# Latent projection: key and value weights multiplied through on the chip, uncentred keys, bound rows sent straight to the first two stacks

## The chip, the cores and the metric

One core of one Trainium2 chip runs the whole layer in one launch. The metric is the device time in microseconds of one execution. The profile shows one profiled execution: its span runs from the first to the last instruction, and the execution's own time is a little longer than the span.

## The reference

Two blocks follow each other, each with a residual and a layer norm. The first is attention over 2 batches of 1024 tokens of width 128, with 16 heads of width 8, whose keys and values go through a latent of width 32. The second routes each token to 2 of 32 experts. The change touches only the start of the first:

```
q      = x @ Wq + bq
latent = x @ Wl + bl                  # width 32
k      = latent @ Wk + bk
v      = latent @ Wv + bv
scores = q k^T * 8 ** -0.5            # 16 heads of 8
out    = softmax(scores) v @ Wo + bo
x      = layernorm(x + out)           # then the expert block, and a second layer norm
```

## The kernel before

Everything is in float32 but the scores. For these, q and k of a batch are each split into three bfloat16 parts. The parts are stored to device memory and read back as "stacks": for four heads at a time, 72 rows of part products of q and of k (tiles `qst` and `kst`), so that one bfloat16 matmul over the stack's rows gives the float32 score. A further row of the q stack, row 72 (`PROD`), multiplies a row of -1 in the k stack: it takes a bound of the row's scores off before the exponential, so that no pass for row maxima is needed. The bound of a query is its length times the longest key of its head (`bound`, L718). If the largest bound times the scale is over `SAFE`, a flag is set (L877) and every engine runs `row_maxima` (L276, L414, L902), a loop over 32 heads that finds true maxima.

Order at the start. SP issues the input loads one after another (L235 to L245). TensorE repeats matmuls on zeros (`keep_warm`, L368), then multiplies: latent of batch 0 (L382), q of batch 0 (L386), the same of batch 1, keys from the latent (L390), values from the latent (L396, with the bias as a 33rd row), and squared lengths (L405). ScalarE takes latents, q parts and keys out of PSUM (L694 to L703), with a running sum of the keys; VectorE makes the mean key of each batch (`key_mean`, L844), which ScalarE takes off as it makes the first key part and the squares (L706, L707). ScalarE and VectorE share the making of parts 1 and 2 (L709 to L715, L859 to L864); VectorE also takes the values out (L840). At the end of this VectorE makes the largest lengths (L868 to L872), ScalarE the bounds, and TensorE and VectorE the flag.

SP's queue sets the order of transfers. `store_parts(0)` (L251) stores each part as it comes, q once and k in up to two slots; then SP waits for all these stores and issues the six product loads of unit 0 (L262: heads 0 to 3 of batch 0). ScalarE's queue stores the bounds to device memory (L722). SP waits for the flag and the stored bounds, then issues the load of unit 0's bound rows (L274), unit 1's six product loads, its bound rows, and, when the flag is not set, `store_parts(1)` for the second batch, whose parts VectorE makes at L885 to L900. Inputs for later, zeros and the first eight groups of expert weights follow in the same queue.

Attention then runs over 16 half units. Scores (L446) of three 128-key units go to PSUM, ScalarE takes the exponential (L735), TensorE weighs the values (L467); the two engines take turns in two sets of banks. The first scores wait for unit 0's stack semaphore to show all its transfers (L441): `pe.wait_ge(stacks_in[u], 112 * it + 112)`, that is seven transfers of 16. POOL copies values to `vst` (L1254) once all four value pieces are there. Router and experts come behind attention and are not touched.

Of the kernel before, what the change touches and what calls it, by code (L numbers as in the profile page):

```python
# [12 lines left out]
F32 = mybir.dt.float32  # L13
# [7 lines left out]
P = 128  # L21
# [16 lines left out]
SAFE = 60.0  # L38
# [19 lines left out]
LENGTH_BANK, GATE_BANK = 2, 0  # L58
WARM = 8, 18, 8, 10, 14, 14, 26, 20, 3
# [38 lines left out]
def build(nc, x, xT, Wq, bq, Wl, bl, Wk, bk, Wv, bv, Wo, bo, r1T, r1b, r2T, wgroups, consts, out):  # L98
    ctx = ExitStack()
    with ctx:  # L100
# [20 lines left out]
        wq_s, wl_s = sb("wq_s", [P, D]), sb("wl_s", [P, LAT])  # L121
        wk_s, wv_s = sb("wk_s", [LAT, D]), sb("wv_s", [LAT + 1, D])
        bq_s, bl_s, bk_s = sb("bq_s", [P, 1]), sb("bl_s", [LAT, 1]), sb("bk_s", [P, 1])
        wo_s, bo_s = sb("wo_s", [P, D]), sb("bo_s", [P, D])
        r1x_s, r1s_s, r2_s = sb("r1x_s", [P, HID]), sb("r1s_s", [NST, HID]), sb("r2_s", [HID, E])
        ksum, kneg = sb("ksum", [P, B, 2]), sb("kneg", [P, B])

# [36 lines left out]
        with ExitStack() as region:  # L164
            xT_s = sb("xT_s", [P, T], F32, region)
            lat_s = [sb(f"lat_s{b}", [LAT + 1, S], F32, region) for b in range(B)]
# [43 lines left out]
        names = ("consts_in x_in latent_in xT_in wqkv_in bias_in wo_in router_in lat_one "  # L210
                 "q_ps lat_ps k_ps v_ps lat_ready k_f_ready k_mean v_ready q_f_ready "
                 "q_rest k_rest q_parts_ready k_parts_ready q_stored k_stored "
                 "q_sq_ready k_sq_ready heads_ready lengths_ps bound_step bound_ready gate_ready gate_ps flag_ready bound_stored "
# [20 lines left out]
        def _(sp):  # L234
            sp.dma_start(wl_s[:, :], Wl).then_inc(s["latent_in"], 16)  # L235
            sp.dma_start(xT_s[:, 0:S], xT[:, 0:S]).then_inc(s["latent_in"], 16)
            sp.dma_start(wq_s[:, :], Wq).then_inc(s["wqkv_in"], 16)
            sp.dma_start(xT_s[:, S:T], xT[:, S:T]).then_inc(s["xT_in"], 16)
            sp.dma_start(wk_s[:, :], Wk).then_inc(s["wqkv_in"], 16)
            sp.dma_start(wv_s[0:LAT, :], Wv).then_inc(s["wqkv_in"], 16)  # L240
            sp.dma_start(wv_s[LAT:LAT + 1, :], bv.rearrange("(a n) -> a n", a=1)).then_inc(s["wqkv_in"], 16)
            sp.dma_start(bl_s[:, :], bl.rearrange("(n a) -> n a", a=1)).then_inc(s["bias_in"], 16)
            sp.dma_start(bq_s[:, :], bq.rearrange("(n a) -> n a", a=1)).then_inc(s["bias_in"], 16)
            sp.dma_start(bk_s[:, :], bk.rearrange("(n a) -> n a", a=1)).then_inc(s["bias_in"], 16)
            sp.dma_start(cst[:, :], consts).then_inc(s["consts_in"], 16)  # L245
# [25 lines left out]

            def load_shift(it, u):
                sg = shift_d[bass.ds((it * 2 + u) * HPG, HPG)].rearrange("h r t -> r h t")
                sp.dma_start(qst[u][PROD:PROD + NSPLIT, :, :], sg).then_inc(stacks_in[u], 16)  # L274
# [21 lines left out]
            sp.wait_ge(s["zero_stored"], 16)  # L296
            sp.wait_ge(s["bound_stored"], 16 * B)
            with sp.If_ne(over, 0):
                store_parts(1)
                sp.wait_ge(s["q_stored"], 16 * 3 * B)  # L300
                sp.wait_ge(s["k_stored"], 16 * 5 * B)
                row_maxima()
            load_shift(0, 0)
            load_products(0, 1, stacks_in[1])
            load_shift(0, 1)
            with sp.If_eq(over, 0):
                store_parts(1)
                sp.wait_ge(s["q_stored"], 16 * 3 * B)
                sp.wait_ge(s["k_stored"], 16 * 5 * B)
            sp.dma_start(xres[:, :, :], x.rearrange("(n p) d -> p n d", p=P)).then_inc(s["x_in"], 16)  # L310
# [51 lines left out]
        def _(pe):  # L362
# [13 lines left out]
            q_bank, k_bank = (0, 6), (2, 4)  # L376
            pe.wait_ge(s["latent_in"], 32)
            for b in range(B):
                if b:
                    pe.wait_ge(s["xT_in"], 16)  # L380
                for c in range(2):
                    pe.matmul(PS[0:LAT, k_bank[b] + c, :], wl_s[:, :], cols(b, c), start=True, stop=True).then_inc(s["lat_ps"], 1)  # L382
                if b == 0:
                    pe.wait_ge(s["wqkv_in"], 16 * 4)
                for c in range(2):
                    pe.matmul(PS[:, q_bank[b] + c, :], wq_s[:, :], cols(b, c), start=True, stop=True).then_inc(s["q_ps"], 1)  # L386
            for b in range(B):
                for c in range(2):
                    pe.wait_ge(s["lat_ready"], 2 * b + c + 1)
                    pe.matmul(PS[:, k_bank[b] + c, :], wk_s[:, :], lat_s[b][0:LAT, c * 512:(c + 1) * 512],  # L390
                              start=True, stop=True).then_inc(s["k_ps"], 1)
            pe.wait_ge(s["lat_one"], 2)
            for b in range(B):
                pe.wait_ge(s["q_f_ready" if b else "q_rest"], 1)
                for n in range(BT):
                    pe.matmul(PS[:, q_bank[b] + n // 4, (n % 4) * P:(n % 4 + 1) * P], lat_s[b][:, n * P:(n + 1) * P],  # L396
# [961 lines left out]
```

## Time and profile before

| | us |
|---|---|
| runs shown | 454.79, 463.82, 465.93 (median 463.82) |
| profiled execution, its own time | 454.16 |
| its span, first to last instruction | 452.4 |
| PE busy | 379.6 (84%) |
| ACT busy | 300.3 (66%) |
| DVE busy | 161.8 (36%) |
| POOL busy | 86.3 (19%) |

PE is TensorE, ACT ScalarE, DVE VectorE, POOL GpSimd, SP the engine that issues most transfers; a q behind an engine (SPq) is its instruction queue. Of a span in three pieces, 0 to 40.27 us lies before the first score matmul, attention follows, and router, experts and the last norm close it. "Granted clock" is the share of TensorE's full clock: 1.00 is 2.4 GHz, 0.50 is 1.2 GHz.

### The profile page before, as it was taken

Reading aid. Unit: us, or ns where it says so; the run is one execution under the profiler, and the core shown is the slowest. Engines: PE = TensorE matmul, PEld = TensorE weight load, DVE = VectorE, ACT = ScalarE, POOL = GpSimd, SP = SyncE. Lnnn points to the kernel's source line nnn. Section 1 sums busy time; section 2 is a strip of 40 time slices with the busy share of each in tenths; the row PEclk is TensorE's granted clock in tenths of the full one; section 3 lists DMA queues with packets and bytes.
Section 4 is the critical chain, followed back from the end, with each engine's and each line's share of the span. In section 5 each row is a group of like instructions: output and inputs, shape, how many; then the busy total and the mean of one; then the engine's idle time right before and its main releaser. Section 6 shows DMA issues by size and latency. Waiting matters only on the chain.

```text
span 452.4 us, 9631 instructions
## 1 busy us (share of the span) xinstructions
PE 379.6 (84%) x3942; PEld 179.4 (40%) x3942; DVE 161.8 (36%) x441; ACT 300.3 (66%) x319; POOL 86.3 (19%) x77
## 2 busy tenths in 40 slices
PE   8985999999999989999999999989138699999400
PEld 2631333333333333333343333443013399999400
DVE  4484011001101110111037668467988333333163
ACT  3643999999999999999999999746000022222136
POOL 9300040000000000000001112020700365753402
PEclk9757999999999999999999999995659999999855
DMA  4259589935000540004231000000000079950063
GB/s 140 70 167 178 188 265 414 348 68 107 0 0 0 107 102 4 0 0 92 60 62 33 17 3 25 2 23 0 0 1 0 16 61 271 325 158 6 18 186 93
DMA packets 26244, 40.83 MB, mean 90 GB/s; under 512 B 3233, under 2 KB 15980, under 8 KB 26216
## 3 DMA queue, kind: packets, MB, share of 16 engines
q1 hardware_dynamic: 24872, 38.66, 29.3%
q0 software_dynamic: 1280, 1.72, 3.3%
q8 instruction: 19, 0.31, 0.3%
q10 hardware_dynamic: 64, 0.07, 0.1%
q14 instruction: 9, 0.07, 0.1%
HBM read 31.45 MB, written 9.90 MB: 91 GB/s over the span
## 4 chain that ended last, share of the span: by engine, by line
PE 46%; ACT 23%; issue 17%; DVE 7%; DMA 5%; ACTq 1%; SPq 0%; POOL 0%; POOLq 0%; DVEq 0%
ACT probs L735 19%; PE PS L446 14%; PE PS L467 11%; PE PS L631 6%; PE PS L653 3%; PE PS L636 2%; DMA shift_d<-bound 1%; PE PS L498 1%; DMA rt<-routed_d 1%; DVE xres L1202 1%; PE PS L648 1%; DMA xT_s<-in_xT 1%; ACT xres L800 1%; PE PS L382 1%; PE PS L390 1%
## 5 line engine op out<-in xcount | busy, mean ns | idle before, releaser
L735 ACT ACTIVATE probs<-PS 128x1536 f32<-128x1536 f32 (+1 forms) x176 | 236.1, 1417 | 15.1 <-PE PS L446 12.8
L446 PE MATMUL PS<-qst,kst 96*32 96x512 bf16 x2048 | 143.5, 385 | 14.9 <-ACT probs L735 9.4
L467 PE MATMUL PS<-probs,vst 128*32 128x512 f32 x1024 | 133.0, 596 | 0.3 <-ACT probs L735 0.3
L446 PEld LDWEIGHTS PS<-qst,kst 96*32 96x32 bf16 x2048 | 48.0, 96 | 138.5 <-ACT probs L735 84.3
L931 DVE STREAM_TRANSPOSE o_rows<-PS 128x512 f32<-128x512 f32 x16 | 11.5, 716 | 180.1 <-PE PS L467 180.1
L789 ACT ACTIVATE sil<-PS 128x320 f32<-128x320 f32 (+1 forms) x32 | 11.8, 370 | 75.6 <-PE PS L631 73.2
L467 PEld LDWEIGHTS PS<-probs,vst 128*32 128x32 f32 x1024 | 30.8, 111 | 27.8 <-ACT probs L735 1.6
L1254 POOL COPY vst<-v_s 128x256 f32<-128x256 f32 x8 | 3.2, 399 | 169.0 <-PE PS L467 134.0
L371 PE MATMUL PS<-zero 128*128 128x512 bf16 x103 | 32.3, 483 | 1.4 <-DVE zero L815 1.4
L631 PE MATMUL PS<-xg,ring 128*128 128x80 f32 x256 | 31.3, 275 | 0.4 <-DVE xg L1171 0.4
L631 PEld LDWEIGHTS PS<-xg,ring 128*128 128x128 f32 x256 | 29.9, 192 | 1.0 <-issue 1.0
L1307 POOL DMA_INDIRECT xrow<-x_d,gidx x20 | 20.5, 1025 | 35.7 <-issue 35.4
L1186 DVE SCALAR_TENSOR_TENSOR hact<-sil,PS 128x320 f32<-128x320 f32 (+1 forms) x32 | 12.3, 404 | 37.5 <-ACT sil L789 37.5
L1313 POOL DMA_INDIRECT routed_d<-yrow,sidx x20 | 19.9, 997 | 25.1 <-DVE yrow L1176 22.6
L371 PEld LDWEIGHTS PS<-zero 128*128 128x128 bf16 x103 | 11.9, 119 | 18.5 <-issue 10.8
L1270 POOL TENSOR_TENSOR lrstd<-lss,power 128x4 f32<-128x4 f32 x8 | 8.2, 1022 | 56.2 <-DVE lss L985 41.5
L653 PE MATMUL PS<-hact,ring 128*128 128x80 f32 x128 | 16.2, 270 | 0.0
L783 ACT ACTIVATE yT<-PS 128x160 f32<-128x160 f32 x16 | 4.9, 303 | 16.8 <-PE PS L653 16.8
L653 PEld LDWEIGHTS PS<-hact,ring 128*128 128x128 f32 x128 | 15.9, 192 | 0.0
L806 ACT ACTIVATE sq<-xres,lsum 128x128 f32<-128x128 f32 x16 | 6.2, 389 | 13.9 <-DVE lsum L1205 13.9
L564 PE MATMUL PS<-cst,segtop 128*80 128x128 f32 x1 | 0.4, 436 | 14.5 <-DVE segtop L1100 14.5
L1202 DVE SCALAR_TENSOR_TENSOR xres<-rt,w,xres 128x128 f32<-128x128 f32 x32 | 9.2, 347 | 8.7 <-DMA rt<-routed_d 8.5
(214 smaller groups left out, 353.7 us busy)
## 6 DMA issues: line engine op xcount, KB each, us to landing
ring<-in_wgroups SPq DMA_DIRECT2D x16, 960.0 KB, 8.4
kst<-kparts_d SPq DMA_DIRECT2D x24, 192.0 KB
qst<-qparts_d SPq DMA_DIRECT2D x24, 192.0 KB
kparts_d<-k_parts SPq DMA_DIRECT2D x10, 256.0 KB, 4.6
routed_d<-zero SPq DMA_DIRECT2D x8, 256.0 KB, 2.9
rt<-routed_d SPq DMA_DIRECT2D x8, 256.0 KB, 4.8
qparts_d<-q_parts SPq DMA_DIRECT2D x6, 256.0 KB, 5.8
xT_s<-in_xT SPq DMA_DIRECT2D x2, 512.0 KB, 4.7
```

The costliest lines, as they stand in the source:

```text
L371: pe.matmul(PS[:, bank, :], idle[:, 0:P], idle[:, P:P + 512], start=True, stop=True)
L446: mm = pe.matmul(PS[strip, 3 * (g % 2) + k % GU, :], kst[u][:, hd, c * P + 32 * j:c * P + 32 * j + 32], qst[u][:, hd, ih * QH:(ih + 1) * Q ...
L467: mm = pe.matmul(PS[32 * hd:32 * hd + 32, 6 + u, :], vst[u][:, c, hd, :], probs[:, of % ERING, k % GU, :], start=(c == 0), stop=(c == BT - 1),
L631: mm = pe.matmul(PS[:, 4 * par + 1 + e, c * CAP:(c + 1) * CAP], w[:, o:o + P], xg[:, tokens + e * CAP:tokens + (e + 1) * CAP], start=True, ...
L653: mm = pe.matmul(PS[:, 4 * par, 256 + e * CAP:256 + (e + 1) * CAP], w[:, o:o + D], hact[:, par, e, c * CAP:(c + 1) * CAP], start=False, st ...
L735: act.activation(probs[:, g % ERING, 0:n, :], PS[:, 3 * (g % 2):3 * (g % 2) + n, :], ACT.Exp, scale=SCALE).then_inc(s["exp_done"], 1)
L789: act.activation(sil[:, par, blocks, :], PS[:, 4 * par + 1 + blocks.start:4 * par + 1 + blocks.stop, 0:2 * CAP], ACT.Silu).then_inc(s["sil ...
L931: dve.transpose(o_rows[:, u, :], PS[:, 6 + u, :]).then_inc(s["norm_done"], 1)
L1186: dve.scalar_tensor_tensor(hact[:, par, blocks, :], sil[:, par, blocks, :], factor, PS[:, 4 * par + 1 + blocks.start:4 * par + 1 + blocks. ...
L1202: dve.scalar_tensor_tensor(xres[:, n, :], rt[:, k, n, :], w2[:, n, k:k + 1], xres[:, n, :], ALU.mult, ALU.add, accum_out=lsum[:, n:n + 1] ...
L1307: pool.indirect_dma_start(xrow[:, c % XRING, :], None, x1_d, bass.IndirectOffsetOnAxis(ap=gidx[:, c:c + 1], axis=0), bounds_check=T - 1, o ...
L1313: pool.indirect_dma_start(routed_d, bass.IndirectOffsetOnAxis(ap=sidx[:, c:c + 1], axis=0), yrow[:, c, :], None, bounds_check=2 * T - 1, o ...
```

## The change

The weights `Wl Wk` and `Wl Wv` are multiplied on the chip, so keys and values come straight from x; their biases become `bl Wk + bk` and `bl Wv + bv`. The latent itself, the mean of keys and its subtraction are gone. The limit `SAFE` goes from 60 to 35. The bound rows of units 0 and 1 go from the `bound` tile to the stack's row 72 by transfers of one head each (two from ScalarE's queue, two and four from SP's); later units still read them from device memory. Input loads are cut anew and spread over SP's and ScalarE's queues. The first warming goes from 8 to 12 matmuls, that ahead of attention from 18 to 6.

```diff
-SAFE = 60.0
+SAFE = 35.0
-WARM = 8, 18, 8, 10, 14, 14, 26, 20, 3
+WARM = 12, 6, 8, 10, 14, 14, 26, 20, 3
 # SP
-            sp.dma_start(wl_s[:, :], Wl).then_inc(s["latent_in"], 16)
-            sp.dma_start(xT_s[:, 0:S], xT[:, 0:S]).then_inc(s["latent_in"], 16)
...
+            sp.dma_start(xT_s[:, 0:512], xT[:, 0:512]).then_inc(s["xT_in0"], 16)
+            sp.dma_start(cst[:, C_ID:C_ID + P], consts[:, C_ID:C_ID + P]).then_inc(s["ident_in"], 16)
+            sp.dma_start(wq_s[:, :], Wq).then_inc(s["wq_in"], 16)
+            sp.dma_start(xT_s[:, 512:S], xT[:, 512:S]).then_inc(s["xT_in1"], 16)
+            sp.dma_start(xT_s[:, S:T], xT[:, S:T]).then_inc(s["xT_in2"], 16)
+            sp.dma_start(bv_s[:, :], bv.rearrange("(a n) -> a n", a=1).broadcast_to([P, D])).then_inc(s["bv_in"], 16)
+            sp.dma_start(cst[:, C_ID + P:], consts[:, C_ID + P:]).then_inc(s["consts_in"], 16)
...
+            def load_bound(u, heads):
+                for hd in heads:
+                    h = u * HPG + hd
+                    sp.dma_start(qst[u][PROD:PROD + 1, hd, :], bound[h:h + 1, :]).then_inc(stacks_in[u], 16)
...
             load_products(0, 0, stacks_in[0])
+            sp.wait_ge(s["bound_ready"], 1)
+            load_bound(0, range(2, HPG))
+            for b in range(B):
+                sp.dma_start(shift_d[b * H:(b + 1) * H, 0, :], bound[b * QUAD:b * QUAD + H, :]).then_inc(s["bound_stored"], 16)
             sp.wait_ge(s["flag_ready"], 1)
...
-            sp.wait_ge(s["bound_stored"], 16 * B)
-            load_shift(0, 0)
-            load_products(0, 1, stacks_in[1])
-            load_shift(0, 1)
             with sp.If_eq(over, 0):
+                load_products(0, 1, stacks_in[1])
+                load_bound(1, range(HPG))
                 store_parts(1)
 # TensorE
+            pe.transpose(PS[0:LAT, 3, 0:P], wl_s[:, :], ident).then_inc(s["wlT_ps"], 1)
+            pe.wait_ge(s["wlT_ready"], 1)
+            pe.wait_ge(s["latent_in"], 16 * 3)
+            pe.wait_ge(s["bl_spread"], 1)
+            pe.matmul(PS[:, 4, 0:D], wlT_s[:, :], wk_s[:, :], start=True, stop=True).then_inc(s["through_ps"], 1)
+            for first, stationary, moving in ((0, wlT_s, wv_s[:, :]), (D, bl_rows, wv_s[:, :]), (2 * D, wk_s, bl_s[:, :])):
+                mm = pe.matmul(PS[:, 5, first:first + moving.shape[1]], stationary[:, :], moving, start=True, stop=True)
+            mm.then_inc(s["through_ps"], 1)
...
+            queries(0, 0)
+            queries(0, 1)
+            pe.wait_ge(s["wlk_ready"], 1)
+            keys(0, 0)
+            keys(0, 1)
+            queries(1, 0)
+            queries(1, 1)
...
+            keys(1, 0)
+            keys(1, 1)
...
+            values(0, 0)
+            values(0, 1)
...
+            lengths(0, 0)
+            lengths(0, 1)
+            lengths(1, 1)
+            lengths(1, 0).then_inc(s["lengths_ps"], 1)
+            values(1, 0)
...
+            values(1, 1)
+            keep_warm(WARM[1], 5)
...
-                    pe.wait_ge(stacks_in[u], 112 * it + 112)
+                    pe.wait_ge(stacks_in[u], 112 * it + 160)
 # ScalarE: six small loads in its own queue first, then
+            act.activation(parts[0][:, 0, :], two(0), ACT.Identity, bias=bq_s[:, :]).then_inc(s["q_parts_ready"], 1)
+            act.activation(parts[1][:, 0, :], two(2), ACT.Identity, bias=key_bias[:, :]).then_inc(s["k_parts_ready"], 1)
             act.wait_ge(s["q_rest"], 1)
+            act.activation(q_sq[:, 0, :], two(0), ACT.Square, bias=bq_s[:, :]).then_inc(s["q_sq_ready"], 1)
             act.activation(parts[0][:, 1, :], q_f[0][:, :], ACT.Copy).then_inc(s["q_parts_ready"], 1)
             act.wait_ge(s["k_rest"], 1)
             act.activation(parts[1][:, 1, :], k_f[0][:, :], ACT.Copy).then_inc(s["k_parts_ready"], 1)
+            act.activation(k_sq[:, 0, :], two(2), ACT.Square, bias=key_bias[:, :]).then_inc(s["k_sq_ready"], 1)
+            act.activation(k_sq[:, 1, :], two(4), ACT.Square, bias=key_bias[:, :]).then_inc(s["k_sq_ready"], 1)
...
+            act.wait_ge(s["stack_set"], 4)
+            for hd in range(2):
+                act.dma_start(qst[0][PROD:PROD + 1, hd, :], bound[hd:hd + 1, :]).then_inc(stacks_in[0], 16)
 # VectorE
+            dve.wait_ge(s["wlT_ps"], 1)
+            dve.tensor_copy(wlT_s[:, :], PS[0:LAT, 3, 0:P]).then_inc(s["wlT_ready"], 1)
+            dve.tensor_copy(bl_rows[:, :], bl_s[:, 0:1].broadcast_to([LAT, P])).then_inc(s["bl_spread"], 1)
             for ih in range(2):
                 dve.memset(o_rows[:, ih, :], 1.0).then_inc(s["norm_done"], 1)
...
+            dve.wait_ge(s["through_ps"], 2)
+            dve.tensor_copy(wlk_s[:, :], PS[:, 4, 0:D]).then_inc(s["wlk_ready"], 1)
+            dve.tensor_copy(wlv_s[:, :], PS[:, 5, 0:D]).then_inc(s["wlv_ready"], 1)
+            dve.tensor_tensor(key_bias[:, :], PS[:, 5, 2 * D:2 * D + 1], bk_s[:, :], ALU.add).then_inc(s["key_bias_ready"], 1)
+            dve.tensor_tensor(value_bias[:, :], PS[:, 5, D:2 * D], bv_s[:, :], ALU.add).then_inc(s["value_bias_ready"], 1)
...
```

On VectorE the first remainder of q (L831) follows, the cast of L852, the first remainder of k (now out of PSUM), q of batch 1 (L834), part 2 of q (L862), part 2 of k (L864), k of batch 1, then the largest lengths. The four value pieces, with the bias added as they leave PSUM, now stand behind the gate's product and the flag.

## Rows read from the trace of the kernel before

**Rows 1.** The page's costliest group: busy us, mean ns of one, idle before.

```profile
L735 ACT ACTIVATE probs<-PS 128x1536 f32<-128x1536 f32 (+1 forms) x176 | 236.1, 1417 | 15.1 <-PE PS L446 12.8
```

**Rows 2.** Busy times by stage: stretch, its length, engines, clock, DMA share, GB/s.

```profile
0.00:40.27 40.27, 31.82 (x91) 14.11 (x92) 24.88 (x37) 17.54 (x24) 14.98 (x12) 0.79 0.49 130
```

**Rows 3.** The chain that ended last, 0 to 80: start us, us, what.

```profile
7.88 1.91 PE PS L386 x4
...
13.54 4.03 PE PS L390 x8
17.57 3.72 PE PS L396 x16
...
22.35 1.29 DVE k_f L859
23.67 1.06 ACT k_parts L711
...
30.84 5.32 DMA shift_d<-bound
...
36.43 3.79 DMA qst<-shift_d
...
40.27 1.28 PE PS L446 x12
```

**Rows 4.** Timeline, first 16 us: start us, us, engine, line, idle before.

```profile
1.45 3.60 PE L371 MATMUL PS<-zero 128*128 128x512 bf16 x8 [1.45 <-DVE zero L815]
...
3.81 0.48 DVE L819 MEMSET o_rows<- 128x512 f32 x1 [0.17 <-issue]
...
6.12 0.91 DVE L822 MEMSET vst<- 128x1024 f32 x1 [0.16 <-issue]
...
9.83 1.11 ACT L698 ACTIVATE q_parts<-PS,bq_s 128x1024 bf16<-128x1024 f32 x1 [0.43 <-PE PS L386]
...
12.09 1.28 DVE L831 SCALAR_TENSOR_TENSOR q_f<-PS,bq_s,q_parts 128x1024 f32<-128x1024 f32 x1 [5.05 <-ACT q_sq L699]
...
14.78 0.17 DVE L852 CAST headbf<-cst 128x32 bf16<-128x32 f32 x1
```

**Rows 5.** Timeline, 19 to 31 us.

```profile
19.61 0.69 DVE L840 COPY v_s<-PS 128x512 f32<-128x512 f32 x1 [2.90 <-PE PS L396]
...
24.75 1.18 SPq L259 DMA_DIRECT2D kparts_d<-k_parts  x2
24.75 1.23 DVE L864 TENSOR_TENSOR k_parts<-k_f,k_parts 128x1024 bf16<-128x1024 f32 x1
...
26.63 0.61 SPq L259 DMA_DIRECT2D kparts_d<-k_parts  x1
...
27.84 1.23 DVE L868 TENSOR_REDUCE longest<-PS 128x1 f32<-128x1024 f32 x1 [0.66 <-PE PS L405]
...
29.58 0.26 PE L410 MATMUL PS<-cst,gate 64*1 64x64 f32 x1 [1.78 <-DVE gate L872]
...
30.00 0.35 SPq L269 DMA_DIRECT2D kst<-kparts_d  x1
```

**Rows 6.** List of DMA issues, 0 to 80: count, KB each, us to landing.

```profile
qst<-qparts_d SPq DMA_DIRECT2D x6, 192.0 KB
...
wl_s<-in_Wl SPq DMA_DIRECT2D x1, 16.0 KB, 1.6
```

**Rows 7.** Busy times by stretch: the last three columns are clock, DMA share, GB/s.

```profile
16.70:33.60 16.90, 14.97 (x53) 8.73 (x52) 11.54 (x19) 9.66 (x12) 0.79 (x2) 0.50 0.48 139
33.80:40.50 6.70, 2.19 (x14) 0.81 (x16) 4.97 (x6) 0.00 (x0) 0.00 (x0) 1.00 0.82 158
40.60:47.30 6.70, 6.43 (x56) 1.63 (x52) 0.00 (x0) 5.49 (x4) 0.00 (x0) 0.50 1.03 219
30.00:36.00 6.00, 5.76 (x18) 2.05 (x16) 5.73 (x9) 1.67 (x2) 0.00 (x0) 0.69 0.69 151
36.00:38.00 2.00, 0.00 (x0) 0.00 (x0) 1.93 (x3) 0.00 (x0) 0.00 (x0) 1.00 0.79 156
...
47.36:56.88 9.52, 9.00 (x124) 3.00 (x117) 0.00 (x0) 8.54 (x8) 0.00 (x0) 1.00 0.49 178
```

More of the change, by code:

```diff
@@ L270, in load_products, with reload_shift @@
                     sp.dma_start(qst[u][rows, :, :], qg).then_inc(done, 16)
+            def load_bound(u, heads):
+                for hd in heads:
+                    h = u * HPG + hd
+                    sp.dma_start(qst[u][PROD:PROD + 1, hd, :], bound[h:h + 1, :]).then_inc(stacks_in[u], 16)
+            def reload_shift(u, done):
+                for hd in range(HPG):
+                    sp.dma_start(qst[u][PROD:PROD + NSPLIT, hd, :], shift_d[u * HPG + hd]).then_inc(done, 16)
             def load_shift(it, u):
@@ L387, in _ @@
[L387 to L396, printed above, removed]
-                              wv_s[:, :], start=True, stop=True).then_inc(s["v_ps"], 1)
@@ L398, in _ @@
-            pe.wait_ge(s["heads_ready"], 1)
-            pe.wait_ge(s["k_f_ready"], 2)
-            for b in range(B):
-                for first, squares, ready in ((B * QUAD, k_sq, "k_sq_ready"), (0, q_sq, "q_sq_ready")):
-                    pe.wait_ge(s[ready], b + 1)
-                    for c in range(2):
-                        mm = pe.matmul(PS[first + b * QUAD:first + (b + 1) * QUAD, LENGTH_BANK + c, :], headbf[:, :],
-                                       squares[:, b, c * 512:(c + 1) * 512], start=True, stop=True, skip_group_check=True)
@@ new lines, in _, with queries, keys, values @@
+            mm.then_inc(s["through_ps"], 1)
+            def queries(b, c):
+                pe.matmul(PS[:, (0, 6)[b] + c, :], wq_s[:, :], cols(b, c), start=True, stop=True).then_inc(s["q_ps"], 1)
+            def keys(b, c):
+                pe.matmul(PS[:, (2, 4)[b] + c, :], wlk_s[:, :], cols(b, c), start=True, stop=True).then_inc(s["k_ps"], 1)
+            def values(b, c):
+                for n in range(4 * c, 4 * c + 4):
+                    mm = pe.matmul(PS[:, (0, 6)[b] + c, (n % 4) * P:(n % 4 + 1) * P], xT_s[:, b * S + n * P:b * S + (n + 1) * P],
+                                   wlv_s[:, :], start=True, stop=True)
+                mm.then_inc(s["v_ps"], 1)
@@ new lines, in lengths @@
+            def lengths(b, which):
+                first, squares, ready = ((0, q_sq, "q_sq_ready"), (B * QUAD, k_sq, "k_sq_ready"))[which]
+                pe.wait_ge(s[ready], b + 1)
+                for c in range(2):
+                    mm = pe.matmul(PS[first + b * QUAD:first + (b + 1) * QUAD, LENGTH_BANK + c, :], headbf[:, :],
+                                   squares[:, b, c * 512:(c + 1) * 512], start=True, stop=True, skip_group_check=True)
+                return mm
+            pe.wait_ge(s["wq_in"], 16)
@@ L833, in _ @@
+            dve.wait_ge(s["consts_in"], 16)
+            dve.tensor_copy(headbf[:, :], cst[:, C_HEAD:C_HEAD + QUAD]).then_inc(s["heads_ready"], 1)
+            dve.wait_ge(s["k_parts_ready"], 1)
+            dve.wait_ge(s["key_bias_ready"], 1)
+            dve.scalar_tensor_tensor(k_f[0][:, :], two(2), key_bias[:, 0:1], parts[1][:, 0, :], ALU.add, ALU.subtract
+                                     ).then_inc(s["k_rest"], 1)
             dve.wait_ge(s["q_ps"], 4)
             dve.tensor_scalar(q_f[1][:, :], two(6), bq_s[:, 0:1], None, ALU.add).then_inc(s["q_f_ready"], 1)
-            def values(b):
-                for c in range(2):
-                    dve.wait_ge(s["v_ps"], BT * b + 4 * c + 4)
-                    dve.tensor_copy(v_s[:, b, :, 4 * c:4 * c + 4, :, :].rearrange("p g n h d -> p n g (h d)"),
-                                    PS[:, (0, 6)[b] + c, :].rearrange("p (n g hd) -> p n g hd", n=4, g=HGS)
-                                    ).then_inc(s["v_ready"], 1)
@@ L864, in _ @@
             dve.tensor_tensor(parts[1][:, 2, :], k_f[0][:, :], parts[1][:, 1, :], ALU.subtract).then_inc(s["k_parts_ready"], 1)
[L865 removed]
+            dve.wait_ge(s["k_sq_ready"], 2)
+            dve.tensor_scalar(k_f[1][:, :], two(4), key_bias[:, 0:1], None, ALU.add).then_inc(s["k_f_ready"], 1)
             dve.wait_ge(s["lengths_ps"], 1)
```

140 lines of the change are left out of this document (60 added, 80 removed).

## The prediction

> **What bounds the kernel now.** I read the page's costliest groups first, then the busy times by stage, then the chain of waits of the first 80 us, and last the timeline of that stretch, engine by engine. Attention is paced by ScalarE's exponentials: 176 of them are busy 236.1 us and wait only 15.1 us in all [rows 1]. The diff leaves that loop, the router and the experts as they are, so what can move is the time before the first score matmul, 40.27 us in which no engine is full [rows 2]. There the reader is to follow one chain [rows 3, 5]: projections on TensorE, key mean on VectorE, remainder of k (22.35), key part 1 on ScalarE (23.67), key part 2 on VectorE (24.75 to 25.98), its store (issued 26.63), the wait for that store, unit 0's product loads (first issue 30.00), scores at 40.27. The chain's own account of the last stretch is another: it runs through the bounds, stored (30.84 to 36.2) and loaded back (36.43 to 40.23), because the load of bound rows is the last of seven transfers that the scores wait for. The first question is therefore what lands just before it. Unit 0's products are six loads of 192 KB, 1.18 million bytes [rows 6]. At 151 GB/s from 30 to 36 us 0.906 million have moved; the other 0.274 at 156 GB/s take 1.76 us more: the last byte moves at 37.8 [rows 7]. The quickest landing in this stretch is 1.6 us from issue [rows 6], so the products are there at about 39.4, and the bound rows only 0.8 us later. The two paths end almost together, and the products' path is the one that sets the gain.
>
> **Part 1, the projections.** In the changed code TensorE repeats 12 warming matmuls instead of 8: at 3.60/8 = 0.45 us each it is free at 1.45 + 5.4 = 6.85 [rows 4]. A small transpose (0.26, as the gate's [rows 5]), a copy of 32 by 128 and the spreading of `bl` on VectorE (0.2 us each, between 0.17 for 32 columns and 0.69 for 512 [rows 4, 5]) bring it to 7.5. Now VectorE has its six memsets of constants ahead of the copy of the multiplied weights, which before ran while it had nothing else to do: 3.81 to 7.03, that is 3.2 us [rows 4]. So `Wl Wk` is in SBUF only at 7.5 + 3.2 + 0.25 = 11.0. TensorE meanwhile does the four small products (4 times 0.26, to 8.5) and q of the first batch (1.91, a pair of 512 columns [rows 3], to 10.4), then waits 0.6 us. Keys of the first batch take another 1.91, to 12.9. The loads hide: x's first half was there at 5.6 before, and is cut in two now.
>
> **Part 2, parts of k.** ScalarE makes key part 0 in 1.11 us [rows 4], to 14.0. VectorE takes the remainder (1.28 [rows 4]) to 15.4. ScalarE has the q squares and q part 1 ahead of key part 1: 14.0 + 3 times 1.11 = 17.4. VectorE has q of batch 1 (1.28) and part 2 of q (1.23) ahead of key part 2: 15.4 + 1.28 + 1.23 = 17.95, then 1.23 [rows 5]: 19.2, with a little for semaphores 19.25. SP has issued the two key-part-1 stores at 17.45 (1.18) and q part 2 at 18.65 (0.6) by then, so the last store is issued at 19.25 where it was 26.63 [rows 5]: 7.4 us earlier. What has gone is the second stage of the projection (the 4.03 us of L390 and the first 3.72 us of L396 [rows 3]), the key mean, and a wait behind values. The stores are the same eight transfers in the same order and spacing, so the wait for them is the same 3.37 us (26.63 to 30.00 [rows 5]): products are issued from 22.6 and end at 39.4 - 7.4 = 32.0.
>
> **Part 3, bound rows.** ScalarE's squares end at 17.4 + 3 times 1.11 = 20.7, lengths on TensorE near 21.3, the maximum at 22.6 (1.23 [rows 5]), kmax and the bounds at 23.9. SP has issued the products by 25.05 (0.4 us each), so the bounds are ready before it asks for them. Its two rows queue behind the products on the same ring, as the old transfer did; ScalarE's two go beside them. Saved is between nothing and the 0.8 us above; at the far ends, it saves the whole 3.79 us of the old load [rows 3] if the products were there much earlier than I reckon, and loses up to 0.8 if four single rows land later than one transfer of twelve. I take 0.5. The cover of the bound chain is about 8 us (23.9 against the drain of the products at 32); were it gone, every us of delay would count in full.
>
> The Trainium skill ("DMA: Bandwidth & Descriptors", section "Anatomy of one DMA") gives each transfer a fixed cost near 2 us, most of it the receipt of the last write and worst for device memory; by it, a store and a load saved would be an estimate of 4 us, not 0.5. No run here shows the products waiting for that receipt; the rates of [rows 7] say that they are still moving. It is the second rival.
>
> **Part 4, what moves under cover.** Values leave PSUM on VectorE only after the flag, four pieces of 0.69 from about 24, done near 27; POOL's copy follows, and the first weighing is due after 32: 5 us of cover. Unit 1's products go out behind the flag (near 26.5) and stream right behind unit 0's: 1.18 million bytes at 156 GB/s, 7.6 us, so 39.6, with four rows at 40. They are due 11 exponentials after the first scores, 11 times 236.1/176 = 14.8 us, at 47: 7 us of cover. The second batch's parts, x, and the expert weights keep their place behind these and their distance to the scores. The ten waits at L441 instead of seven cost no instruction. The 12 warming matmuls taken off ahead of attention cost nothing either: TensorE is idle for the products after them in both versions.
>
> **Sum.** 7.4 + 0.5 = 7.9 us, first scores at 32.4. Against the profiled execution's 454.16 that is 446.3. The runs shown have their median 9.66 us above that execution, and I have no row for the difference: it stays on both kernels, and is in the upper end of the range.
>
> **Rivals.**
> First, the projections run at the lower clock. The granted clock fell to 0.50 from 16.7 to 33.6, while TensorE was busy with the 32-row products of L390 and L396 [rows 7, 3]; the full-size products of L386 before that took 1.91 us for a pair of 512 columns, half of what a pair takes at 0.50. The changed code has small products again from 6.85 to 8.5, with waits for VectorE between. If the clock falls there, q and keys of the first batch take 3.8 us each: 8.5 + 7.6 = 16.1 instead of 12.9, and the gain shrinks by 3.2 to 4.7: 449.5. For it: a fall did come in this stretch. Against: only four such products stand there now, where L390 and L396 followed each other from 13.54.
> Second, the bound's round trip was the real limit, as the chain says. Then products were waiting, and the 3.79 us go as well: 454.16 - 7.4 - 3.79 = 443.0. For it: the chain's account. Against: the rates.
> Third, attention starts at the lower clock and stays there. Before, the clock was at 1.00 through the idle wait to 40.5 and fell with the first scores, to 47.3 [rows 7]. In that stretch 56 matmuls ran in 6.7 us, 8.4 a us; after it 124 in 9.5 us, 13.0 a us: each us at the lower level costs up to 0.36 us. If it lasts as long as the longest stretch with work, 16.9 us [rows 7], 10.2 us more cost 3.7: 450.0. The Trainium skill ("TensorE: Matmul & The Clock Gate", section "HAM oscillation — how this bites in real kernels") says that an engine that idles for a transfer is throttled again and starts its next burst cold, which speaks against a shorter warming. This case's trace, with 1.00 before the scores and 0.50 in them, shows the cold start even with 18 warming matmuls.
> Fourth, on the slow side: the guard. With the mean left on, lengths of keys grow and the limit falls to 35; if the largest bound passes it, all engines run the loop over 32 heads, whose VectorE part alone is 8 maxima of 128 by 1024 a head at 1.23 us [rows 5], 9.8 us, 315 us in all: over 760. It decides at 35. From the reference's inputs I work out 26.7 (15.9 with the mean off), so the branch isn't taken unless the product of lengths is off by 31%.
>
> **How the numbers follow.** A 7.9 us gain, 1.7%, within 1.5 us either way: 0.52. First rival: 0.17. Second: 0.19. Third: 0.08, of which the far end, over 20 us of low clock, comes out slower. Guard: 0.02. A delay that I have not seen: 0.02. A difference of 2%, 9.1 us, is about what a measurement of this kernel can tell from no change; it lies at 445.1. Faster by over 2%: the second rival and a quarter of the forecast's own spread, 0.32. Slower by over 2%: 0.05. Within: 0.63. The range goes down to the second rival with 1.5 us to spare, 441.5, and up to the first rival and to the forecast against the median, 463.82 - 7.9 = 455.9: 456.5.
>
> **What would show it.** Right: last key store issued near 19.3, first product load near 22.6, first scores near 32.4, attention as long as before, and memsets on VectorE just before the copy of the weights. The first rival shows as a granted clock of 0.50 before 13 us and pairs of products of 3.8 us. The second shows as first scores under 9 us after the first product load. The third shows as a low clock for over 7 us after the first scores. The prediction is wrong if scores start before 30 or after 35, or if the stretch behind them changes its length by over 2 us.

## The result, and the profile after

The change makes the kernel 1.2% faster: the ratio to the kernel before is 0.988, interval 0.984 to 0.991, and 0.987 (0.984 to 0.990) when the changed kernel was run again beside the experiments. The median of four executions is 449.45 us (448.07 to 459.97) against 462.44 for the kernel before (454.79 to 465.93). Some executions of most kernels are 1.5 to 3% longer, with a lower clock mostly behind attention (0.53 to 0.73 at 360 to 380 us, where the others have 1.00): the ratios leave them out, and the five experiments of which only such an execution was profiled (e0, e5 to e8) are read no further than the end of attention. The profiled execution of the changed kernel took 450.35 us against 454.16, span 448.4. So 3.8 us were gained there where 7.9 were forecast; the two ratios, on some 454 us, make it 5.6 to 5.9.

The loop of exponentials is what it was [rows 1]. The page's group, with busy time, mean of one and idle time before them:

```profile
L778 ACT ACTIVATE probs<-PS 128x1536 f32<-128x1536 f32 (+1 forms) x176 | 236.0, 1416 | 13.7 <-PE PS L492 11.4
```

The changed kernel's chain of waits, from 1.45 us to the first scores (start us, us, what), answers to [rows 3]:

```profile
1.45 4.51 PE PS L386 x12
5.96 0.12 PE PS L393
6.10 0.28 DVE wlT_s L860
6.38 1.38 DVE bl_rows L862
...
7.90 0.45 PE PS L397 x2
8.36 0.89 PE PS L399 x6
9.25 3.71 PE PS L403 x4
12.96 2.94 PE PS L406 x4
15.98 1.12 ACT k_parts L747
17.13 1.28 DVE k_f L896
18.41 1.19 DVE q_f L899
19.61 1.13 DVE q_parts L901
20.74 1.15 DVE k_parts L903
21.90 3.94 DMA kparts_d<-k_parts
25.93 0.40 SPq L264
...
29.28 6.68 DMA qst<-bound
36.00 1.50 PE PS L492 x12
```

The links are those of the forecast: warming, transpose, `Wl Wk`, keys, key parts, the wait for the stores, products (first issue 25.93, was 30.00), scores at 36.00 where they were at 40.27. Gone are the second stage of the projection, the key mean and the wait behind values. Four links are longer than forecast: `bl_rows`, 1.38 on the chain for 0.2; the q pair of L403 and the key pair of L406, 3.71 and 2.94 for 1.91 each; and the wait for the stores, 4.03 (21.90 to 25.93) for 3.37.

The timeline around the first of them (start us, us, engine, line, in brackets the idle time before):

```profile
4.17 3.50 POOL L1276 MEMSET qst<- 32x4096 bf16 x1
...
5.79 0.27 PE L393 MATMUL PS<-cst,wl_s 128*32 128x128 f32 x1
6.10 0.28 DVE L860 COPY wlT_s<-PS 32x128 f32<-32x128 f32 x1 [4.71 <-PE PS L393]
6.31 1.44 DVE L862 COPY bl_rows<-bl_s 32x128 f32<-32x128 f32 x1
...
7.62 3.59 POOL L1275 MEMSET kst<- 32x4096 bf16 x1
...
7.90 0.45 PE L397 MATMUL PS<-wk_s,wlT_s 32*128 32x128 f32 x2 [1.83 <-DVE bl_rows L862]
...
9.72 0.22 DVE L874 COPY wlk_s<-PS 128x128 f32<-128x128 f32 x1
...
25.08 1.11 ACT L760 ACTIVATE bound<-PS,kmax 64x1024 bf16<-64x1024 f32 x1 [2.14 <-DVE kmax L910]
```

The copy that spreads `bl` over 128 columns stops at 7.75, when GpSimd's second memset (4.17 to 7.67) has just ended; TensorE stands idle for 1.83 us until then. The bounds are ready at 26.19, just after the first product load goes out.

Busy times by stretch, as in [rows 7] (PE, PEld, DVE, ACT, POOL, then clock, DMA share, GB/s):

```profile
8.50:15.20 6.70, 6.70 (x12) 3.19 (x12) 2.71 (x7) 1.11 (x1) 6.31 (x4) 0.50 0.09 33
15.30:32.30 17.00, 11.31 (x57) 6.35 (x55) 14.77 (x21) 9.35 (x9) 1.99 (x2) 1.00 0.68 177
36.00:42.50 6.50, 6.23 (x56) 1.78 (x60) 0.00 (x0) 4.75 (x4) 0.00 (x0) 0.50 0.91 207
```

Up to 8.4 us, just behind the idle stretch, the granted clock is 1.00 (2.4 GHz). From there it is at 0.50 (1.2 GHz) while q and keys are computed, and back at 1.00 from 15.3. Before, the low stretch stood at 16.7 to 33.6 [rows 7], with TensorE at work ahead of it and no such gap. The changed kernel starts attention at 0.50, low from 32.3 to 42.6, 6.6 us of it behind the first scores; the kernel before started at 1.00 and fell 0.3 us later, for 6.8 us [rows 7]. From first scores to the end it took 450.35 - 36.00 = 414.35 us, and 454.16 - 40.27 = 413.89 before; of these 0.46 us more, 0.27 lie within the span.

### The profile page after: what moved, and what is told of

Read it like the earlier page. It is cut to its first block, busy times and chain, and to the rows that moved or that the text cites. A ratio compares the mean times of both kernels' runs of the same rounds, so it can differ in the third digit from the quotient of the medians.

```text
span 448.4 us, 9620 instructions
## 1 busy us (share of the span) xinstructions
PE 370.6 (83%) x3935; PEld 177.4 (40%) x3935; DVE 164.4 (37%) x441; ACT 294.7 (66%) x307; POOL 87.7 (20%) x77
## 4 chain that ended last, share of the span: by engine, by line
PE 45%; ACT 22%; issue 18%; DVE 8%; DMA 5%; SPq 1%; ACTq 0%; POOL 0%; POOLq 0%; DVEq 0%
ACT probs L778 19%; PE PS L492 14%; PE PS L513 11%; PE PS L677 6%; PE PS L699 3%; PE PS L682 2%; DMA qst<-bound 1%; DMA rt<-routed_d 1%; PE PS L386 1%; PE PS L544 1%; DVE xres L1240 1%; PE PS L694 1%; ACT xres L843 1%; DMA kparts_d<-k_parts 1%; PE PS L403 1%
## 5 line engine op out<-in xcount | busy, mean ns | idle before, releaser
L969 DVE STREAM_TRANSPOSE o_rows<-PS 128x512 f32<-128x512 f32 x16 | 11.5, 716 | 175.1 <-PE PS L513 175.1
L1292 POOL COPY vst<-v_s 128x256 f32<-128x256 f32 x8 | 4.4, 549 | 171.9 <-PE PS L513 134.0
L386 PE MATMUL PS<-zero 128*128 128x512 bf16 x95 | 28.4, 464 | 1.4 <-DVE zero L858 1.4
L1351 POOL DMA_INDIRECT routed_d<-yrow,sidx x20 | 20.0, 1000 | 25.1 <-DVE yrow L1214 22.6
L386 PEld LDWEIGHTS PS<-zero 128*128 128x128 bf16 x95 | 10.8, 117 | 16.2 <-issue 8.8
L699 PEld LDWEIGHTS PS<-hact,ring 128*128 128x128 f32 x128 | 15.9, 192 | 0.0
```

Of the source, the lines that this page charges most:

```text
L386: pe.matmul(PS[:, bank, :], idle[:, 0:P], idle[:, P:P + 512], start=True, stop=True)
L699: mm = pe.matmul(PS[:, 4 * par, 256 + e * CAP:256 + (e + 1) * CAP], w[:, o:o + D], hact[:, par, e, c * CAP:(c + 1) * CAP], start=False, st ...
L969: dve.transpose(o_rows[:, u, :], PS[:, 6 + u, :]).then_inc(s["norm_done"], 1)
L1351: pool.indirect_dma_start(routed_d, bass.IndirectOffsetOnAxis(ap=sidx[:, c:c + 1], axis=0), yrow[:, c, :], None, bounds_check=2 * T - 1, o ...
```

## The experiments

e1 to e4 ask what holds the first copy, whether the clock is the loss, whether the bounds' way matters, and whether a warm start of attention is worth anything; e5, e6, e8 and e9 take the change apart; e7 puts its order right. In the table, "products" is the first load of unit 0's products, "stretch" the time from there to the first scores, and the ratio is to the kernel before.

| kernel | products | scores | stretch | ratio (interval) |
|---|---|---|---|---|
| before | 30.00 | 40.27 | 10.27 | 1 |
| changed | 25.93 | 36.00 | 10.07 | 0.988 (0.984 to 0.991) |
| changed, again | 24.24 | 33.67 | 9.43 | 0.987 (0.984 to 0.990) |
| e1_fill | 22.71 | 32.81 | 10.10 | 0.988 (0.984 to 0.993) |
| e2_pool_waits | 21.75 | 31.65 | 9.90 | 0.989 (0.985 to 0.992) |
| e3_bounds_stored | 25.78 | 35.70 | 9.92 | 0.998 (0.986 to 1.011) |
| e4_warm40 | 22.82 | 33.15 | 10.33 | 0.988 (0.980 to 0.995) |
| e5_values_last | 27.90 | 37.77 | 9.87 | 0.999 (0.995 to 1.004) |
| e6_uncentred | 26.46 | 38.48 | 12.02 | 0.998 (0.995 to 1.001) |
| e7_parts_first | 21.97 | 31.85 | 9.88 | 0.984 (0.981 to 0.987) |
| e8_uncentred_direct | 24.73 | 35.41 | 10.68 | 0.990 (0.985 to 0.995) |
| e9_direct_only | 30.43 | 40.87 | 10.44 | 1.017 (1.007 to 1.028) |

**Matmuls in the gap.** The changed kernel with eight warming matmuls behind the transpose, where TensorE had been idle:

```
     pe.transpose(PS[0:LAT, 3, 0:P], wl_s[:, :], ident).then_inc(s["wlT_ps"], 1)
+    keep_warm(8, 7)
     pe.wait_ge(s["wlT_ready"], 1)
```

> Changed kernel with eight warming matmuls on zeros put on TensorE between the transpose of Wl and the wait for its copy, where it stood idle from 5.96 to 7.90 us. Theory (the clock): the fall to 0.50 at 8.4 us cost the change most of what it missed. Then the clock stays at 1.00 through the first q and keys, their pairs take 1.9 us instead of 3.7 and 2.9, the first product load is issued near 23 us instead of 25.93, first scores near 33 instead of 36.0, and the execution is about 3 us shorter than the changed kernel's 450.35, near 447. Rival (the loss lies in the work of VectorE and ScalarE): product loads stay at 25.5 to 26.5 whatever the clock does, time within 1 us of the changed kernel's.

The same stretch by busy times, and below it two lines of its timeline:

```profile
8.50:15.20 6.70, 6.70 (x22) 3.34 (x21) 5.16 (x10) 3.51 (x4) 6.30 (x4) 1.00 0.23 64
```

```profile
22.71 0.40 SPq L264 DMA_DIRECT2D kst<-kparts_d  x1
...
32.81 2.75 PE L493 MATMUL PS<-qst,kst 96*32 96x512 bf16 x24 [8.02 <-DMA qst<-bound]
```

The clock stays at 1.00 where it was 0.50, TensorE does 22 matmuls there instead of 12, and products and scores both come 3.2 us earlier, as expected. The low clock in the projections is thus worth the 3.2 us that the first rival gave it. The profiled execution took 447.43, 2.9 us less than the changed kernel's: the earlier start was kept to the end.

**GpSimd held back.** The changed kernel, with GpSimd's second memset waiting until `bl` is spread:

```
     pool.memset(kst[u][64:STACK, :, :], -1.0).then_inc(s["stack_set"], 1)
+    if u == 0:
+        pool.wait_ge(s["bl_spread"], 1)
```

> Changed kernel in which POOL starts its second, third and fourth stack memset only after VectorE has spread bl over its rows. Theory (VectorE was held by POOL): the spreading, a copy of 32 by 128 that took 1.44 us and ended just after a POOL memset, takes 0.1 to 0.4 us, and the first small product starts near 6.7 us instead of 7.90. Rival (the instruction is slow in itself, for its broadcast source): it takes 1.3 to 1.5 us again. In either case the clock may still fall, as TensorE still waits; if it does, first scores move by at most 1.2 us from 36.0; if it does not, they are near 32 to 33. Stacks are set near 17 us, before their loads.

Its timeline:

```profile
6.05 0.20 DVE L862 COPY bl_rows<-bl_s 32x128 f32<-32x128 f32 x1
...
6.32 3.50 POOL L1278 MEMSET qst<- 32x4096 bf16 x1 [2.09 <-DVE bl_rows L862]
...
9.73 1.99 PE L406 MATMUL PS<-xT_s,wlk_s 128*128 128x512 f32 x4 [0.40 <-DVE wlk_s L874]
...
12.02 1.28 DVE L893 CAST headbf<-cst 128x32 bf16<-128x32 f32 x1
```

The same copy takes 0.20 us. TensorE's gap ahead of the small products is then 0.60 us instead of 1.83, the clock does not fall, q and keys take 1.99 each, and the scores start at 31.65. So the cause of the first loss is shown: a VectorE copy held by a GpSimd memset. It appears again in the last line: the cast of `headbf`, 0.17 before [rows 4], takes 1.28 and ends with the memset that GpSimd now does later. With that one copy at the size that the forecast gave it, the profile is also near the forecast: products 21.75 for 22.6, scores 31.65 for 32.4, 446.01 us for 446.3. In part two errors cancel there: keys were done at 11.7, not 12.9, and the wait for the stores took 4.0, not 3.37.

Both kernels started scores 3.2 and 4.4 us earlier than the changed kernel's profiled execution and took 447.43 and 446.01 us in theirs. Yet their ratios do not differ from the changed kernel's: their four executions each lie at 447.04 to 449.77 and 446.01 to 449.44. The next run gives a likely reason, though it does not show it.

**The changed kernel again**, unaltered, in five rounds.

> The changed kernel once more, unaltered. Theory (whether the clock falls in the projections differs from one execution to the next): executions spread from 446.5 to 450.5 us, the lower ones without a fall before 25 us; a profile in which VectorE's spreading of bl ends just behind POOL's memset as before. Rival (the fall belongs to the kernel): the profile again shows 0.50 from about 8 to 15 us, first scores near 36, and no execution under 448.

The busy times of one stretch of its profile, and the line behind the gap in three profiles: this one, e3's and e4's, whose code is the same up to there:

```profile
9.00:12.30 3.30, 3.30 (x4) 1.30 (x5) 1.51 (x5) 0.00 (x0) 3.30 (x2) 0.50 0.05 19
```

```profile
7.90 0.46 PE L397 MATMUL PS<-wk_s,wlT_s 32*128 32x128 f32 x2 [1.58 <-DVE bl_rows L862]
...
7.91 0.54 PE L396 MATMUL PS<-wk_s,wlT_s 32*128 32x128 f32 x2 [1.98 <-DVE bl_rows L860]
...
7.90 0.45 PE L397 MATMUL PS<-wk_s,wlT_s 32*128 32x128 f32 x2 [0.98 <-DVE bl_rows L862]
```

Here the clock was low for 3.4 us (8.9 to 12.4), not 6.8, and the scores started at 33.67. In e4 it did not fall there at all: products went out at 22.82, scores began at 33.15, without a filling matmul. The gap always ends with the same memset, so its length depends on when warming ends, and the low stretch goes with it: 1.98 us of idleness and 6.8 us low in e3, 1.83 and 6.8 in the changed kernel's first profile, 1.58 and 3.4 here, 0.98 in e4 and 0.60 in e2 with none. That is an order in five executions; no run sets the length of the gap alone. The six executions of the changed kernel that the ratios count lie at 448.07, 448.07, 448.22, 448.54, 450.35 and 450.67; the profiled one is among the two longest. That the first four had a shorter fall was not seen, as they were not profiled; the lowest of them is also above the 446.5 that I had expected. Nor need a shorter fall reach the end: in this profile attention was low for 9.4 us from its start and took 231.41 us from first scores to the start of the last exponentials, 1.4 more than the 229.98 of the first profile, which gave back 1.4 of the 2.3 us won.

**Bounds through device memory.** The changed kernel, with the bounds of units 0 and 1 stored and loaded back as before:

```
-    for hd in range(2):
-        act.dma_start(qst[0][PROD:PROD + 1, hd, :], bound[hd:hd + 1, :]).then_inc(stacks_in[0], 16)
+    for b in range(B):
+        act.dma_start(shift_d[b * H:(b + 1) * H, 0, :], bound[b * QUAD:b * QUAD + H, :]).then_inc(s["bound_stored"], 16)
...
-    sp.wait_ge(s["bound_ready"], 1)
-    load_bound(0, range(2, HPG))
...
+    sp.wait_ge(s["bound_stored"], 16 * B)
+    load_shift(0, 0)
```

> Changed kernel with the bound rows of units 0 and 1 stored to device memory and loaded back, one transfer of three rows by four heads each, as in the kernel before. Theory (unit 0's products are what the scores wait for): first scores stay within 0.7 us of 36.0, and the stretch from first product load to first scores stays near 10.1 us. Rival (the round trip was the limit): first scores 3 to 4 us later, near 39.5, time 3 to 4 us above the changed kernel's 450.35.

The end of its chain before the scores:

```profile
26.61 5.22 DMA shift_d<-bound
...
31.90 3.76 DMA qst<-shift_d
```

The store and the load are back on the chain with the durations of before, and the scores start 0.3 us earlier than with the direct rows. The chain names the last semaphore; by the stretch, 9.92 us with the round trip and 10.07 without, the products land about when it does. The timing is undecided (449.81, 449.83 and 456.14 in the three executions that its ratio counts); its profiled execution took 449.81, 0.5 us below the changed kernel's.

**Direct rows alone.** The kernel before with its bound rows of units 0 and 1 sent from SBUF to SBUF, everything else as it was:

```
+    sp.wait_ge(s["bound_ready"], 1)
+    load_bound(0, range(2, HPG))
...
-    load_shift(0, 0)
     load_products(0, 1, stacks_in[1])
-    load_shift(0, 1)
+    load_bound(1, range(HPG))
```

> Kernel before with its bound rows of units 0 and 1 sent from SBUF, nothing else altered. Theory (products are the limit, the bounds are covered): first product load to first scores 9.7 to 10.3 us, where it was 10.27, time within 0.7 us of the kernel before. Rival (the chain's account, the round trip through device memory is the limit): that stretch shrinks to 7 us or less, time 3 us or more lower.

```profile
30.43 0.35 SPq L269
...
33.13 0.61 SPq L275
...
33.78 7.04 DMA qst<-bound
```

In this chain the rows are last again, and the stretch is 10.44 us where it was 10.27. No gain: the profiled execution took 455.26. The ratio rests on two executions and I read no loss from it.

**A warm start of attention.** The changed kernel with `WARM[1] = 40` instead of 6, so that TensorE works until the scores are due:

```
-WARM = 12, 6, 8, 10, 14, 14, 26, 20, 3
+WARM = 12, 40, 8, 10, 14, 14, 26, 20, 3
```

> Changed kernel with 40 instead of 6 warming matmuls behind the values, enough to reach from 26.5 to about 35 us, just before the first scores. Theory (attention starts cold for want of warming): the clock is 1.00 when the scores start and stays there, the stretch of 6.6 us at 0.50 after them is gone, and the time falls by 1 to 2.4 us below the changed kernel's. Rival (the scores themselves bring it down, as they did in the kernel before): the clock falls after the first scores as before, and the time stays within 0.7 us.

```profile
33.15:37.40 4.25, 2.83 (x48) 1.08 (x52) 0.00 (x0) 3.36 (x3) 0.00 (x0) 1.00 0.93 203
37.50:40.80 3.30, 3.30 (x28) 1.07 (x24) 0.00 (x0) 2.02 (x2) 0.00 (x0) 0.50 1.05 328
```

Attention starts at 1.00 and falls to 0.50 after 4.3 us, for 3.4 us where the changed kernel's was low for 6.6 from the start. From the first scores to the start of the last exponentials it took 229.98 us all the same, to the hundredth what the changed kernel took. This start bought nothing. Its profiled execution took 449.11: of the 2.85 us by which its scores came earlier than the changed kernel's, 1.24 reached the end, the rest was lost mostly behind attention.

**Values behind key part 2.** The kernel before, with only `values(0)` moved, which stood ahead of the last key part on VectorE:

```
     key_mean(0)
-    values(0)
     key_mean(1)
...
     ALU.subtract).then_inc(s["k_parts_ready"], 1)
+    values(0)
     values(1)
```

> Kernel before with one alteration: VectorE takes the first batch's values out of PSUM only after key part 2, as the change does. Theory (part of what the change won is that k's remainder no longer waits behind the values): remainder of k starts near 20.5 instead of 22.35, first product load near 28.1 instead of 30.00, first scores near 38.4 instead of 40.27, time about 1.9 us less. Rival (the values were no hindrance): first scores stay within 0.5 us of 40.27.

```profile
22.57 1.21 DVE k_parts L863
23.79 2.39 DVE v_s L840 x4
```

Key part 2 ends at 23.8, 2.2 us earlier than at [rows 5], and the scores start 2.5 us earlier (38.4 expected). Some 0.4 us of this are the clock's: it fell at 18.7 here, not at 16.7, and the pair of L390 took 3.64 us instead of 4.03. The timed executions show no difference: their interval reaches down to 2.4 us of gain.

**Keys uncentred.** That kernel with the mean left on the keys and the guard's limit at 35, the latent still computed and projected, the bounds still stored:

```
-    for b in range(B):
-        for c in range(2):
-            act.activation(k_f[b][:, c * 512:(c + 1) * 512], ..., accum_out=ksum[:, b, c:c + 1])
-    act.wait_ge(s["k_mean"], 1)
-    act.activation(parts[1][:, 0, :], k_f[0][:, :], ACT.Identity, bias=kneg[:, 0:1])
+    act.wait_ge(s["k_ps"], 2)
+    act.activation(parts[1][:, 0, :], two(2), ACT.Identity, bias=bk_s[:, :])
...
```

> Kernel before with values taken out last and the mean of keys not taken off (keys leave PSUM straight into their parts, SAFE 35); the latent is still computed, weights are not multiplied together, bounds go through device memory. Theory (with the clock at 0.50 in the projections the multiplied weights win nothing): first product load near 24.6, first scores near 34.7, ahead of the changed kernel's 36.0, time near 448.5. Rival (the multiplied weights carry the gain): first scores at 37 or later, time over 451.

```profile
28.20 1.12 ACT bound L714
...
29.77 6.32 DMA shift_d<-bound
...
36.36 2.08 DMA qst<-shift_d
...
38.48 1.50 PE PS L447 x12
```

The products went out at 26.46 (24.6 expected), the bounds were ready only 2.9 us after that, and the stretch is 12.0: here the scores did wait for the round trip. The last byte of the products moved at 34.9, 8.4 us behind their first load, and nothing moved until 37.1. The scores came 3.8 us later than I expected: half of that in this wait, half ahead of the products, where the first pair of the latent took 3.62 us and that of q 2.35, for 2.29 and 1.91 in the kernel before.

**Uncentred, and direct rows.** The last kernel with the bound rows sent as in the change: all of the change but the multiplied weights and the recut first loads.

> The run with uncentred keys and values last, in which first product load to first scores took 12.0 us and the scores waited for the loaded bounds, with the bound rows of units 0 and 1 now sent from SBUF as in the change. So it is the change without the multiplied weights and the recut input loads. Theory (the direct rows pay only where the bounds are later than the products): the stretch from first product load to first scores is 9.8 to 10.3 us again, and undisturbed executions lie near 451, 1.5 to 2 us under the 452.7 of the run with stored bounds and 2 to 3 over the changed kernel's 448.4. Rival (the scores wait for the bounds either way): the stretch stays at 11.5 us or more.

The end of its chain, and the busy times of its first scores:

```profile
29.61 5.76 DMA qst<-bound
...
35.41 0.86 PE PS L466 x12
```

```profile
35.41:42.00 6.59, 5.17 (x76) 1.91 (x80) 1.23 (x1) 5.70 (x5) 0.00 (x0) 1.00 0.89 188
```

The stretch is 10.68, between the 9.8 to 10.3 of the one theory and the 11.5 of the other: with the bounds 4.2 us behind the first product load, the direct rows cost a little, where the stored ones cost two us. In this execution attention began at 1.00 and stayed there; scores to last exponentials took 228.3 us, 1.7 less than in the changed kernel. The five executions that the ratio counts took 446.85 to 453.37, median 449.44, where I had expected near 451. The ratio, 0.990, overlaps the full change's; beside e6's 0.998 (0.995 to 1.001) it says that in this kernel, whose bounds are late, the direct rows do gain.

**Parts first.** e2 with the squares of q behind key part 1 on ScalarE, and q of the second batch behind key part 2 on VectorE:

```
-    act.activation(q_sq[:, 0, :], two(0), ACT.Square, bias=bq_s[:, :])
     act.activation(parts[0][:, 1, :], ...)
     act.activation(parts[1][:, 1, :], k_f[0][:, :], ACT.Copy)
+    act.activation(q_sq[:, 0, :], two(0), ACT.Square, bias=bq_s[:, :])
...
```

> Changed kernel with POOL's memsets held back as in the run before, and the parts of k first: ScalarE squares q only after key part 1, VectorE takes q of the second batch out only after key part 2. Theory (with the clock up, ScalarE and VectorE between key part 0 and key part 2 set the start): last key store near 16.7 instead of 17.7, first scores near 30.7 instead of 31.65, time near 445. Rival (the stores set it, four of them in a row): first product load no more than 0.4 us earlier than 21.75.

```profile
12.54 1.52 DVE L893 CAST headbf<-cst 128x32 bf16<-128x32 f32 x1
...
17.34 0.60 SPq L250 DMA_DIRECT2D qparts_d<-q_parts  x1
17.99 0.66 SPq L254 DMA_DIRECT2D kparts_d<-k_parts  x1
```

From the start of key part 0 to the last key store it took 5.42 us, 0.5 less than in e2, not the full us that I expected. Key part 2 itself did come 1.1 us sooner (ready 4.8 us behind that start, 5.9 in e2), but SP's queue was then busy with the store of q part 2, and the last key store had to wait for it: the rival, that the stores set it, is half right. The cast is held again (GpSimd's memset ends at 14.02), at no visible cost: k's remainder starts as soon as key part 0 is there. In this execution the transpose came 0.76 us later than in e2, so products went out at 21.97 and the scores came at 31.85. It is the fastest version by its ratio, although the interval touches the changed kernel's: 445.77, 446.06 and 447.18 us in the executions that count, all below the changed kernel's 448.07, 448.22 and 450.67 on the same chip.

## Why the prediction was off, by its own steps

The first rival came true in the profiled execution: priced at 449.5, measured 450.35. The scores at 36.00 lie outside the 30 to 35 that the prediction allowed itself. The forecast of 446.3 fails in **Part 1**, and there at "the spreading of `bl`", sized 0.2 us from VectorE rows that had nothing running on GpSimd beside them. It took 1.44. The rest follows. Warming ended at 5.96, not 6.85, as its last matmuls came faster than the 0.45 us taken for all (their weight loads stand 0.43 us apart up to 4.84, then 0.31); that only lengthened the gap. TensorE was idle until 7.90, the clock fell, the small products took 1.35 for 1.0, q 1.8 more and keys 1.03 more. The 0.6 us of waiting for `Wl Wk` vanished under the slow q pair; where the clock held it shows, at 0.40 (e2). Keys were done at 15.9 instead of 12.9. I had weighed the rival by what TensorE would execute; the fall came behind a wait of another engine, which I had priced too low. That the gap brought it is shown by e1, where matmuls in the gap kept the clock up, and by e2, where the gap was short and it stayed up; it is not the only way to a fall, as the kernel before fell at 16.7 with no such gap ahead.

**Part 2** stands: from keys to the last key store 6.0 us, 6.35 forecast. Its wait for the stores, taken over as 3.37, measured 4.0: 0.7 lost.

**Part 3.** That the products' path and not the bounds' sets the gain is shown: the stretch from first product load to scores is 9.4 to 10.4 us in all ten profiles whose bounds were ready by then or within 1.4 us of it, by either way (e3, e9). The second rival, with its 3.79 us, has fallen. The Trainium skill ("DMA: Bandwidth & Descriptors", section "Anatomy of one DMA — SWDGE (gpsimd) path") puts the fixed cost of a transfer on GpSimd's path near 2 us; if the transfers here, which are on SP's and ScalarE's queues, had it too, a store and a load less would by an estimate have shown as some 4 us. The runs decide otherwise: the stretch is 9.92 us with the store and load (e3), 10.07 and 10.44 without (changed, e9), since they run beside the products. The 0.5 us that I took for the rows was 0.2, and by e3 not even that. One likely reason is in the prediction's opening: the 0.906 million bytes that it took for products contain the bounds' own stores of that time. In e6 the last product byte moved 8.4 us behind the first load, not 7.8; with the 1.6 us to the landing that is, as an estimate, 10.0, and leaves next to nothing of the 0.8 us between the two paths. The cover that I named, 8 us, was too large, as I counted it to the drain of the products without the rows' own 5.8 to 7.1 us from issue to landing: bounds ready 4.2 us behind the first product load cost a little by the direct way (e8), and 2.9 us behind it nearly two us by the stored one (e6).

**Part 4** held: values were done at 27.9, and TensorE waited for no transfer in attention behind the one ahead of the first scores, so unit 1's stack was there when due near 50.8. From the first scores on the execution took 0.46 us more, 0.19 of it outside the span. The guard's branch was not taken.

The sum: scores 3.0 us late from Part 1, 0.35 won in Part 2, 0.7 lost in the wait, 0.3 in the bound rows, 0.46 behind the scores; together 4.1, which is 450.35 less 446.3.

**The third rival** was there at its near end: attention started at 0.50, for 6.6 us behind the first scores, about as long as before. Its price of up to 0.36 us for each low us makes 2.4 for that stretch. Measured were 1.7 (228.29 us to the last exponentials in e8, which never was low, 229.98 in the changed kernel), some 0.26 for each us. But e4, low for only 3.4 us, took 229.98 too, and e5, e7, e6 and e0, low for 8.1, 8.3, 9.2 and 9.4 us, took 230.80, 230.85, 231.33 and 231.41, which is more than 0.36 for each us past 6.6. No one price fits these, and 0.36 is no safe bound; what it depends on was not separated.

**Open.** First, whether holding the clock is worth its 3 us in time: e1 and e2 shortened the profiled executions, but their ratios rest on four executions each and do not part from the changed kernel's, in which a shorter fall was seen too. Second, how the gain divides: uncentred keys with direct rows give 0.990, the whole 0.987 to 0.988; what multiplying the weights adds is not resolved. Third, what the last 10 us ahead of the scores owe to the bound rows themselves, which are last in the chain, and what to the products is not separated beyond the comparisons above. Fourth, `headbf` moved out of the memsets' way was not run.

## What to carry to other kernels

Price a new instruction with what the neighbouring engines do at that moment, not from a row where they were idle: here a copy of 0.2 us lasted until another engine's memset ended, and in three of the four executions profiled with the gap that it made the matmul clock fell behind it. Where two transfers end together, the chain names only the last; removing it gains nothing until the other is shortened, and one experiment that puts it back settles that in a run. When starting a stage earlier does not show in the median, look at how the executions differ before looking for a counter-effect.

## What was not expected of the hardware

A VectorE copy from SBUF to SBUF waits for a running GpSimd memset: `bl_rows` took 1.45, 1.44, 1.19, 0.98 and 0.58 us in five executions (e3, changed, e0, e1, e4), from different starts, and ended at 7.75 or 7.76 each time; 0.20 with the memset held back (e2, e7). The copy of `wlT_s` from PSUM (0.28) ran beside the same memset unhindered. The Trainium skill ("SBUF — State Buffer", section "Who interferes with whom") says that the two engines share one pair of ports as an exclusive lock, that copies and casts can ask for it in their two-port modes, and that the second one is blocked for the whole instruction of the first. The trace agrees with the lock in its durations, in `bl_rows` and in `headbf` (0.17 alone, 1.28 and 1.52 under a memset); which mode a copy ran in, no trace here shows.

A single bound row is no cheap issue. The chain above shows one of 2 KB holding SP for 0.61 us in e9, where a product load of 192 KB holds it for 0.35.
